# Expert stage of a cross-attention and mixture-of-experts block: 60 tiles of 256 rows and 15 of 128 rows in place of 71 tiles of 256

## What was changed

The number of tiles is set from 128-row halves: 15 groups of four 256-row tiles and one 128-row tile. Each expert's rows go to 256-row tiles as long as there are any, and the rest to 128-row tiles. A short tile has four steps in place of eight; in each it treats two of the eight 128-column pieces, side by side in the same PSUM and SBUF tiles that a step of a 256-row tile fills, so the work of ACT and DVE in a step keeps its shape. Its gates are worked out from step 0 on, and the next tile's rows are transposed at step 2. Short tiles have a weight buffer of their own, the third. Seven tiles, one of them short, are held in place of six; the search is spread over the same 48 steps. The tables take more DVE instructions. The loops over tiles run over ten tiles each time.

```diff
-NT = T * K // TS + E - 1
-HOLD = 6
+HS = TS // 2
+
+NHALF = T * K // HS + E - 1
+FIVES = NHALF // 9
+NT, NFULL, NTAB = 5 * FIVES, 4 * FIVES, 5 * FIVES + 5
+HOLD = 7
+LOOP0, ROUNDS, SEARCH = HOLD + 1, 6, 48
...
-    def __init__(self, n, half, par):
-        self.n, self.half, self.par = n, half, par
-
-    def shift(self, k):
-        return At(self.n + k, self.half + (self.par + k) // 2, (self.par + k) % 2)
+    def __init__(self, n, half, par, fifth=0, k=0):
+        self.n, self.half, self.par, self.fifth, self.k = n, half, par, fifth, k
+    def shift(self, d):
+        return At(self.n + d, self.half + (self.par + d) // 2, (self.par + d) % 2, self.fifth + (self.k + d) // 5, (self.k + d) % 5)
+    @property
+    def short(self):
+        return self.k == 4
+    @property
+    def blocks(self):
+        return 1 if self.short else 2
+    @property
+    def chunks(self):
+        return 4 if self.short else 8
+    @property
+    def chunk0(self):
+        return 36 * self.fifth + 8 * self.k
+    @property
+    def added(self):
+        return 144 * self.fifth + 32 * self.k
+    @property
+    def buffer(self):
+        return 2 if self.short else self.k % 2
+    @property
+    def loads(self):
+        return self.fifth + 1 if self.short else 2 * self.fifth + self.k // 2 + 1
+    @property
+    def reused(self):
+        return self.n - (4 if self.short else 1 if self.k >= 2 else 2)
...
+def tile_in_loop(i, j):
+    n = LOOP0 + j
+    return At(10 * i + n, 5 * i + n // 2, n % 2, 2 * i + n // 5, n % 5)
...
+        wb2 = sb("wb2", [128, 4, WPIECE], F16)
+        wb = (wb0, wb1, wb2)
         xe = sb("xe", [128, 2, 2, ROW])
...
-            with eng.Fori(HOLD // 2, (NT - 1) // 2) as i:
-                for j in (1, 2):
+            with eng.Fori(0, ROUNDS) as i:
+                for j in range(10):
                     if chain:
                         chain.n = 0
-                        chain.base = start + (i - HOLD // 2) * (2 * chain.per) + (j - 1) * chain.per
-                    body(At(2 * i + j, i + j // 2, j % 2))
+                        chain.base = start + i * (10 * chain.per) + j * chain.per
+                    body(tile_in_loop(i, j))
                     if chain:
                         assert chain.n == chain.per, (chain.n, chain.per)
             if chain:
-                chain.base, chain.n = start + (NT - 1 - HOLD) * chain.per, 0
-            part(at(NT))
+                chain.base, chain.n = start + 10 * ROUNDS * chain.per, 0
+            for n in range(LOOP0 + 10 * ROUNDS, NT + 1):
+                part(at(n))
...
-                wait(sp, y_filled, t.n - 1)
-                sp.dma_start(wb[t.par][:], wsplit[bass.ds(e * 4, 4)].rearrange("q p c -> p q c"),
-                             cond=new).then_inc(s_wl[t.par], 16)
+                wait(sp, y_filled, t.reused)
+                sp.dma_start(wb[t.buffer][:], wsplit[bass.ds(e * 4, 4)].rearrange("q p c -> p q c"),
+                             cond=new).then_inc(s_wl[t.buffer], 16)
...
-                sp.dma_start(xe[:, t.par], slots[bass.ds(r0, TS)].rearrange("(s p) c -> p s c", p=128)).then_inc(s_xe[t.par], 16)
+                sp.dma_start(xe[:, t.par, 0:t.blocks], slots[bass.ds(r0, HS * t.blocks)].rearrange("(s p) c -> p s c", p=128)
+                             ).then_inc(s_xe[t.par], 16)
...
-                for s in (0, 1):
+                for s in range(t.blocks):
                     pool.indirect_dma_start(out=out[:], out_offset=bass.IndirectOffsetOnAxis(ap=toki[:, t.par, s:s + 1], axis=0),
                                             in_=y[:, t.par, s], in_offset=None, compute_op=ALU.add).then_inc(s_add, 16)
...
-                turn(lambda s, c: xe[:, t.par, s, c * 128:c * 128 + 128]).then_inc(et_filled, 1)
+                turn(lambda s, c: xe[:, t.par, s, c * 128:c * 128 + 128], t.blocks).then_inc(et_filled, 1)
...
+            def pieces(t, c):
+                return [(c, 0, TS)] if not t.short else [(2 * c, 0, HS), (2 * c + 1, HS, HS)]
 
             def gate_up(t, c):
-                u = t.n * 8 + c
+                u = t.chunk0 + c
                 wait(pe, mult_done, u - 3)
                 for part in (0, 1):
-                    last = three(bank[c % 4 // 2][:, c % 2, part * TS:part * TS + TS],
-                                 lambda k: weights(t, part, 0, c, k), lambda k: weights(t, part, 1, c, k),
-                                 lambda k: eTh[:, t.par, k, :], lambda k: eTl[:, t.par, k, :])
+                    for piece, first, cols in pieces(t, c):
+                        last = three(bank[c % 4 // 2][:, c % 2, part * TS + first:part * TS + first + cols],
+                                     lambda k: weights(t, part, 0, piece, k), lambda k: weights(t, part, 1, piece, k),
+                                     lambda k: eTh[:, t.par, k, 0:cols], lambda k: eTl[:, t.par, k, 0:cols])
                 last.then_inc(gu_filled, 1)
 
             y_ps = (ctx_ps, o_ps)
 
             def down(t, c):
-                u = t.n * 8 + c
+                u = t.chunk0 + c
                 pe.wait_ge(hhi_done, u + 1)
                 pe.wait_ge(hlo_done, u + 1)
                 if c == 0:
                     wait(pe, y_out, t.n - 1)
-                for s in (0, 1):
-                    rows = slice(s * 128, s * 128 + 128)
-                    dst = y_ps[t.par][:, s * 256:s * 256 + 256]
-
-                    mm(dst, hh[:, c % 4, rows], weights(t, 2, 0, c), c == 0 and s == 0, False, skip_group_check=True)
-                    mm(dst, hl[:, c % 4, rows], weights(t, 2, 0, c), False, False, skip_group_check=True)
-                    last = mm(dst, hh[:, c % 4, rows], weights(t, 2, 1, c), False, c == 7, skip_group_check=True)
-                if c == 7:
+                for piece, first, cols in pieces(t, c):
+                    for s in range(t.blocks):
+                        rows = slice(first + s * 128, first + s * 128 + 128)
+                        dst = y_ps[t.par][:, s * 256:s * 256 + 256]
+                        mm(dst, hh[:, c % 4, rows], weights(t, 2, 0, piece), piece == 0 and s == 0, False, skip_group_check=True)
+                        mm(dst, hl[:, c % 4, rows], weights(t, 2, 0, piece), False, False, skip_group_check=True)
+                        last = mm(dst, hh[:, c % 4, rows], weights(t, 2, 1, piece), False, piece == 7, skip_group_check=True)
+                if c == t.chunks - 1:
...
-                for c in range(8):
+                for c in range(t.chunks):
                     if not last:
                         if c == 0:
                             pe.wait_ge(et_lo, t.n + 1)
-                            pe.wait_ge(s_wl[t.par], 16 * (t.half + 1))
+                            pe.wait_ge(s_wl[t.buffer], 16 * t.loads)
                             if zero:
                                 pe.wait_ge(s_guess, 16)
                         gate_up(t, c)
                     if c < 2 and not zero:
-                        down(t.prev(), c + 6)
+                        down(t.prev(), t.prev().chunks - 2 + c)
...
-                    if c == 4 and not last:
+                    if isinstance(t.n, int) and 0 < t.chunk0 + c <= SEARCH:
+                        search(t.chunk0 + c - 1)
+                    if c == t.chunks // 2 and not (isinstance(t.n, int) and t.n >= NT - 1):
...
+            link(dve.tensor_scalar(nti[:, 0], cnt[:], float(HS - 1), None, ALU.add))
+            link(dve.tensor_scalar(nti[:, 0], nti[:, 0], HS.bit_length() - 1, None, ALU.logical_shift_right))
+            link(dve.tensor_scalar(nti[:, 1], nti[:, 0], 1, None, ALU.logical_shift_right))
+            link.note(dve.tensor_copy(half_n[:], nti[:, 0]))
+            link(dve.tensor_copy(ntf[:], nti[:, 1]))
+            link(dve.tensor_tensor_scan(full_end[:, 1:9], ones32[:, 0:8], ntf[:], 0.0, ALU.mult, ALU.add))
+            link(dve.tensor_scalar(full_end[:, 1:9], full_end[:, 1:9], float(NFULL), None, ALU.min))
+            link.note(dve.tensor_tensor(part(by_group(tcmp), True), of_tile(fives(tnum[:]), True), of_eight(full_end[:, 1:9], True), ALU.is_ge))
+            link(dve.tensor_tensor(ntf[:], full_end[:, 1:9], full_end[:, 0:8], ALU.subtract))
...
+                gates_at = 0 if t.short else 3
+                for c in range(t.chunks):
+                    u = t.chunk0 + c
...
-                    elif 3 <= c < 7 and not last:
-                        gates(t, 2 * c - 6)
+                    elif gates_at <= c < gates_at + 4 and not last:
+                        gates(t, 2 * (c - gates_at))
...
-                        low_h(t.prev(), 7)
+                        low_h(t.prev(), t.prev().chunks - 1)
...
-                    elif 3 <= c < 7 and not early and not last:
-                        gates(t, 2 * c - 5)
+                    elif gates_at <= c < gates_at + 4 and not early and not last:
+                        gates(t, 2 * (c - gates_at) + 1)
...
-                    if c == 4 and not last:
```

(146 more changed lines are left out.)

## The program it belongs to

```python
# x (32, 256, 256): T = 8192 tokens; 8 experts, 2 per token, H = 256, I = 1024
x = x + tanh(g_xattn[0]) * attention(layernorm(x), ctx)       # 16 heads, 77 + 256 keys
h = layernorm(x).reshape(-1, 256)
probs = softmax(h @ router_gate)
topw, topi = top_k(probs, 2); topw = topw / (topw.sum(-1, keepdims=True) + 1e-09)
gates = zeros((T, 8)).at[arange(T)[:, None], topi].set(topw)
top_g, tok_idx = top_k(gates.T, cap)                          # cap = 1.25 * T * 2 / 8
xe = h[tok_idx]
a = silu(einsum('ech,ehi->eci', xe, gate_w)) * einsum('ech,ehi->eci', xe, up_w)
ye = einsum('eci,eih->ech', a, down_w) * top_g[..., None]
y = zeros_like(h).at[tok_idx.reshape(-1)].add(ye.reshape(-1, 256))
out = x + tanh(g_ffn[0]) * y.reshape(x.shape)
```

## Where the time went without the edit

| | us |
|---|---|
| time, median of 3 (range) | 2134.61 (2133.15 to 2136.54) |
| the profiled execution, its own time | 2136.88 |
| its span | 2135.1 |
| PE busy in the span | 2006.7 (94%) |
| DVE busy | 1437.2 (67%) |
| ACT busy | 1053.1 (49%) |
| stretch 1300 to 1500 us: PE, DVE, ACT busy | 200.00, 110.33, 73.98 |

### Its profile

One profiled execution on the slowest core, in us unless ns is written; L12 is line 12 of the kernel. 1 busy time (PEld: TensorE's weight loads), 2 busy tenths in 40 slices (PEclk: granted clock), 3 DMA queues, 4 the chain that ended last, 5 costly groups with the idle time before them and its releaser, 6 DMA issues. The chain is left out here.

```text
span 2135.1 us, 60091 instructions
## 1 busy us (share of the span) xinstructions
PE 2006.7 (94%) x19025; PEld 1515.4 (71%) x19025; DVE 1437.2 (67%) x4535; ACT 1053.1 (49%) x2812; POOL 845.3 (40%) x995
## 2 busy tenths in 40 slices
PE   4999999999999999769959999999999999999998
PEld 2455555555555555357858888888888888888887
DVE  6688888888888887368835555555555555555554
ACT  1777777777777776323323333333333333333333
POOL 3567777777777775410131121121121112112112
PEclk9999999999999998579979999999999999999999
DMA  3556666656666566130143152422412413314212
GB/s 111 151 182 192 192 196 188 191 187 191 195 197 187 185 191 207 70 135 12 26 94 94 30 152 35 148 32 35 149 31 34 153 30 90 98 30 150 37 30 30
DMA packets 217698, 248.98 MB, mean 117 GB/s; under 512 B 58914, under 2 KB 200996, under 8 KB 217636
## 3 DMA queue, kind: packets, MB, share of 16 engines
q1 hardware_dynamic: 191044, 212.54, 31.6%
q0 software_dynamic: 26592, 35.67, 9.6%
HBM read 326.22 MB, written 101.22 MB: 200 GB/s over the span
## 5 line engine op out<-in xcount | busy, mean ns | idle before, releaser
L885 PE MATMUL pair<-eTh,wb 128*128 128x256 f16 x4544 | 684.4, 273 | 2.1 <-DVE eTl L1431 1.5
L872 ACT ACTIVATE sg<-pair 128x256 f32<-128x256 f32 x568 | 217.6, 383 | 714.8 <-PE pair L885 714.8
L1518 DVE TENSOR_TENSOR h<-sg,pair 128x256 f32<-128x256 f32 x568 | 239.3, 421 | 464.1 <-ACT sg L872 463.1
L769 POOL DMA_INDIRECT out<-y,toki x130 | 202.3, 1556 | 836.8 <-DVE y L1441 785.1
L885 PEld LDWEIGHTS pair<-eTh,wb 128*128 128x128 f16 x4544 | 445.8, 99 | 53.7 <-DVE eTl L1431 1.9
L1216 DVE TENSOR_REDUCE negall<-pair 128x2 f32<-128x666 f32 x512 | 425.8, 833 | 61.5 <-PE pair L885 52.4
L885 PE MATMUL pair<-eTl,wb 128*128 128x256 f16 x2272 | 434.9, 273 | 0.0
L801 ACT ACTIVATE p<-self_ps 128x512 f32<-128x512 f32 x512 | 305.1, 596 | 212.5 <-PE self_ps L885 208.4
L885 PE MATMUL o_ps<-wb,hh 128*128 128x256 f16 x1120 | 229.7, 273 | 22.6 <-DVE hl L1436 22.6
L885 PE MATMUL pair<-kst,qst 48*128 48x333 f16 x1024 | 237.8, 315 | 6.0 <-DMA kst<-k_turn 4.8
L885 PEld LDWEIGHTS pair<-eTl,wb 128*128 128x128 f16 x2272 | 222.8, 98 | 26.3
(11 more groups left out here) (249 smaller groups left out, 2984.6 us busy)
## 6 DMA issues: line engine op xcount, KB each, us to landing
wb<-wsplit SPq DMA_DIRECT2D x73, 3072.0 KB, 11.6
wsplit<-wout SPq DMA_DIRECT2D x32, 768.0 KB, 3.4
xe<-slots SPq DMA_DIRECT2D x72, 260.0 KB, 2.7
kst<-k_turn SPq DMA_DIRECT2D x128, 126.0 KB, 2.5
qst<-q_turn SPq DMA_DIRECT2D x128, 96.0 KB, 2.2
k_turn<-ks SPq DMA_DIRECT2D x32, 336.0 KB, 2.9
xb<-x SPq DMA_DIRECT2D x32, 256.0 KB
q_turn<-qs SPq DMA_DIRECT2D x32, 256.0 KB, 2.2
```

What stands on the lines that cost most here:

```text
L769: pool.indirect_dma_start(out=out[:], out_offset=bass.IndirectOffsetOnAxis(ap=toki[:, t.par, s:s + 1], axis=0), in_=y[:, t.par, s], in_off ...
L872: act.activation(sg[:, c % 2], bank[c % 4 // 2][:, c % 2, 0:TS], ACT.Silu, scale=1.0 / WS).then_inc(silu_done, 1)
L885: return pe.matmul(out_, l, r, start=start, stop=stop, **kw)
L1518: dve.tensor_tensor(h32[:, c % 2], sg[:, c % 2], bank[c % 4 // 2][:, c % 2, TS:2 * TS], ALU.mult).then_inc(mult_done, 1)
```

## On the chip

New time over old: 1.0091, so slower.

The changed kernel takes 2152.58 us (2151.43 to 2158.4) beside 2133.99 us of the kernel before on the same chip: the ratio is 1.0091, with a 95% interval of 1.0078 to 1.0104. It is slower by 0.9%, where 1.8% faster was forecast. The profiled execution of the changed kernel has a span of 2156.3 us.

A forecast was written before the change was run, and what follows sets the result against it. The matrix engine was taken to set the expert stage's pace. Short tiles save 55 us; held-tile wait 4, DVE 6, weight load 4 and tables 3 give back, the end returns 2: -40 us, so 2095 us, between 2083 and 2122.

The forecast's parts named there:

- Narrow matmuls cost half a wide one, with their weight loads hidden: Expert stage, short tiles: a 128-column matmul costs about 0.056 us, its weight load hidden; a short tile takes about 8.2 us.
- the 55 us of the sum: Expert stage: 60 x 16.17 + 15 x 8.2 = 1093 us in place of 71 x 16.17 = 1148, before losses.
- the weight load behind a short tile, 4 us: Expert stage: a weight load behind a short tile has less time to hide, which gives back 4 us.
- The wait behind the held tiles: 4 us more: First gates behind the held tiles wait 22.27 us for scatter-adds; a seventh, short tile adds one, about 4 us.
- DVE crowded in the short tiles: 6 us: Short tiles: gate arithmetic, scaling of y and the next tile's split crowd onto DVE in four steps, 6 us in all.
- The tables, 3 us: The longer table arithmetic costs 3 us.
- the scatter-add that falls away at the end, 2 us: End of the kernel: a scatter-add falls away and returns 2 us.
- the 40 of the forecast: Whole kernel: the net gain in us after all terms, -55 + 4 + 6 + 4 + 3 - 2 = -40.

## Review

### Why the prediction was wrong

The main cause of the slowdown is 39.2 us of gaps on the matrix engine that the change makes, at the jump back of a longer loop and at a weight load issued too late, and about 21 us that the engine then loses at the low clock; together they are more than the 51.7 us of matmuls that the short tiles save. I forecast 2095 us and faster; it was 2152.58 us.

- *Narrow matmuls cost half a wide one, with their weight loads hidden.* Right: 0.055 us measured, 0.056 forecast. A short tile took 8.47 us (from 1517.82 to 1526.29), forecast 8.2. The Trainium skill's page "TensorE: Matmul & The Clock Gate", section "Back-to-back issue gap", has about 81 ns for this form in a stream; the measurement decides, 55 ns here. With both kinds of gap removed PE was busy for 1118.6 us from 920 us on, where the kernel before had 1170.3: 51.7 us less, beside the 55 us of the sum.
- *Missing from the sum: the jump back of a long loop.* The change also puts ten tiles into the body of the loop over tiles, where there were two. The sum has no term for it. Each of the five jumps back costs PE 2.7 to 3.6 us, 15.1 us in all. With PE's loop written out, and nothing else changed, these gaps were gone and the kernel took 2130.87 us, the time of the kernel before; about 1 us was left at each place, where DVE's own loop turns over. And the kernel before, without any short tile, became 43 us slower when its loop got a body of eight tiles: 2176.99 us, with seven gaps of 27.0 us together.
- *Mis-sized: the weight load behind a short tile, 4 us.* It was named, and it cost 24.1 us in seven gaps of about 3.4 us (the 20.5 us that the profile gives to the load and the 3.57 us at 2070.28, which it calls "issue"). The load of 11.41 us stands on its queue behind the row load, which waits for the gates of the tile two before; when it goes out at 1438.83 us, PE has 8.0 us of work left before it stops at 1446.84. The forecast says nothing of how often a change of expert falls on such a tile; the trace has one in every round of ten tiles. A round has eight 256-row tiles, and an even share of the 16384 rows for eight experts is eight such tiles too. With the weight load issued ahead of the row load the seven gaps were gone and the kernel took 2122.91 us.
- *Missing from the sum: the clock.* Behind eleven of the twelve gaps of about 3 us the granted clock fell to its lower level, where twelve wide matmuls take 2.74 us in place of 1.31. From 920 us on PE was busy for 1139.4 us in the changed kernel and for 1118.6 us with both kinds of gap removed, by the same matmuls: 20.8 us. With the loop alone mended the busy time was 1127.7 us, with the load alone 1121.0, so the loss is not a fixed sum for each gap; what sets its size stays open.
- *The wait behind the held tiles: 4 us more.* Right in kind, 6.8 us measured (29.10 in place of 22.27).
- *DVE crowded in the short tiles: 6 us.* It cost nothing in the changed kernel: in the stretch from 1120 us on PE never waits for DVE. With both kinds of gap removed PE waits 8.7 us for it, where DVE itself waits for a scatter-add.
- *The tables, 3 us, and the scatter-add that falls away at the end, 2 us.* The tables took 1.4 us more (8.42 in place of 7.05 us on DVE). The end gave nothing back: the span ends 9.4 us behind the last matmul, where it was 8.8. The short tile's scatter-add waits there for those of the tile before it.

The sum by the profiled executions: 51.7 us less of matmuls, 20.8 us at the low clock, 38.6 us more of gaps (39.2 less 0.6), 6.8 us behind the held tiles, and 5.4 us by which the first matmul of the tiles came later (930.7 and 925.3 us): 19.9 us more. The spans differ by 21.2 us. Of the 5.4 us the tables make 1.4; they began 5.2 us later, behind the part that the change does not touch. In the traces of three kernels with the same tables and the same part before them the first matmul came at 926.9 to 929.6 us, and the profiled execution of the changed kernel was the longest of its four (2158.4 us). So some us of this term may belong to that execution and not to the change.

With both repaired the kernel took 2113.27 us, 0.9% faster than the kernel before. So the short tiles gain 21 us once the two gaps are gone, not the 55 of the bare sum or the 40 of the forecast. By the profiled executions the rest went into waits: 8.7 us for DVE's gates, which waited for a scatter-add, 5.5 us at the jump of DVE's own loop, 8.9 us more behind the held tiles (31.1 in place of 22.2 us on PE), and a first matmul 4.4 us later. These and the 51.7 us saved give 24.2 us less, where the spans differ by 23.3.

### What to carry to other kernels

A diff that halves the work of a saturated engine must be read for what it does to the loops and queues around that engine: here the length of a loop body and the order of two loads on one queue outweighed it. For every shortened step, lay the longest load that must hide behind it beside its new length, and look at what stands ahead of that load on its in-order queue. On a saturated engine count the jumps of a loop whose body is long, look for the same jump on the engine that feeds it, and price a gap of some us at more than its length, since the clock may fall behind it.

### What the runs showed of the hardware

- A jump back over a body of two tiles cost PE nothing that the profile shows; over eight tiles 3.0 to 4.3 us, over ten 2.7 to 3.6 us. Bodies between two and eight were not tried. At its own jump over ten tiles DVE stood still for 2.6 to 3.1 us, with PE's loop written out.
- A gap of about 3 us on PE was often enough for the granted clock to fall from 2.4 to 1.2 GHz for the next steps (behind eleven of the twelve gaps of 2.7 to 3.6 us in the changed kernel), and not always: behind the gap at 1411.20 us of the kernel with the weight load moved the matmuls kept their 0.11 us.
- 128-column f16 matmuls, each with its own 128x128 weight load, ran at 0.055 us, in step with their columns.
